# Cross-attention's weighted sum with the values held in the array, in two 64-column groups

## The chip, the cores and the metric

The kernel runs on one core of a Trainium2 chip. The time is the device time of one execution in microseconds; the median of three runs of the kernel before is 921.52 us (921.2 to 922.39).

## The reference

The reference is one decoder layer in float32 over a batch of 32 sequences of 112 tokens, width 256: self-attention with 16 heads of 16, cross-attention with 4 query heads of 64 and one key/value head over 375 context rows, and a mixture of 8 experts of which each token takes one. Only cross-attention is touched:

```
q = rope(q) * HEAD_DIM ** (-0.5)        # 112 tokens, 4 heads of 64
k = rope(k)                             # 375 context rows, one head of 64
probs  = softmax(where(mem_mask, q k^T, MASK_FILL), axis=-1)
enc    = einsum('BKGTS,BSKH->BTKGH', probs, v)       # 112 x (4 x 64)
x      = x + einsum('BTNH,NHD->BTD', enc, out_w)
```

## The kernel before

**Stages.** The attention part works on one batch element ("sample") at a time and is pipelined by hand over samples. The program of each engine is an explicit list (`iteration`), the same 36 times over (i = -1 to 34, with parts left out at both ends): iteration i works on sample S = i+1 in self-attention's scores, on C = i in self-attention's output and cross-attention's projections, on L = i-1 in cross-attention's softmax and output, on R = i-2 and Q = i-3 in the router. Thirty iterations (i = 1 to 30) have both S and L. No scheduler chooses the order: each engine takes its list in order and waits on semaphores. After the attention part, the tokens are gathered by expert and 35 tiles of 128 rows go through the experts; that part is not touched.

**Cross-attention of a sample.** TensorE writes the scores transposed, keys on partitions (three tiles of 125 keys, `KT = 3`, `KP = 125`), 4 x 112 = 448 columns of heads and tokens (L530), and adds minus the row maximum from `neg_diagx` (L534). ScalarE takes the exponential of each key tile into `probx` (125 x 448, L836). Those column groups lie as (n, u, t): head n + 2u. Then `cross_pv` (L577) forms, for each of the four heads, the output with tokens on partitions: the stationary operand is `probx` (125 keys x 112 tokens), the moving one `vx` (125 keys x 65: 64 values and a column of ones, which gives the softmax denominator). These are 12 matmuls in float32, recorded as 24, and they fill `pvx_ps` (112 x 4 x 65). VectorE takes the reciprocal of four denominators (L1057) and multiplies (L1060, 112 x 256) into `enc`. TensorE turns `enc` (`enc_turn`, two transposes through the helper `turn`, L409), ScalarE copies the result (`enc_copy`, L762) into `encT`, and `out_proj` (L590) multiplies by `wo`.

**The order around it.** TensorE: ... self_max(S, 0) (L482), x2_turn(C) (L409), self_max(S, 1) (L482), **cross_pv(L)** (L577), self_scores(S) (L513), self_shift(S, 0) (L519), q_proj(C) (L466), **enc_turn(L)**, k_turn(C) (three transposes, L409, then L429), self_shift(S, 1), out_proj(L) (L590), q_turn(C), x3_turn(R), v(S) ... VectorE: q_expand(S) (L1007), apply2(C) (L974), stats1(N), self_max(S, 0) and (S, 1) (L1033), **cross_enc(L)** (L1057, L1060), k_rope(C) (L1106 to L1113), q_rope(C) (L1019 to L1028), apply1(N), cross_out(L) (L1119), the router. GpSimd: diagx(L) (L1356), rstd2(C) (L1318, L1320), scatter(Q) (an indirect DMA, L1367), diag(S) (L1347, two selects), rstd1(N), rstd_ctx(S) (L1337, L1339), rstd3(L). self_scores(S) waits for both L1033 reductions, k_turn(C) for the last instruction of k_rope(C), self_shift for the selects of diag(S). ScalarE: exponentials of L, squares(S), x2_copy(C), the copies of the context's keys and values (L805, L812; the values wait for cross_pv of the sample before), self_exp(S, 0), **enc_copy(L)**, k_copy(C), self_exp(S, 1) ...

Of the kernel before, what the change touches and what calls it, by code (L numbers as in the profile page):

```python
# [15 lines left out]
P = 128  # L16
# [21 lines left out]
HQ = 4  # L38
HV = 32
VG = H // HQ  # L40
R = GD + 1
GP = G // 2
GW = GP * T

# [30 lines left out]
def decoder(nc, a, out):  # L75
    with ExitStack() as ctx:
# [77 lines left out]
        pvT = carve(P, [VG, T])  # L154
        kxT = carve(P, [S + KT])
        qxT = carve(P, [GP * T])
        vx = carve(KP, [KT, R])
        mask_rows = carve(P, [S], U8)
        mask_add = carve(P, [S + KT], BF16)
        first_row = carve(P, [2], BF16)  # L160
# [12 lines left out]
        kra = carve(KP, [KT, GD])  # L173
        krb = carve(KP, [KT, GD])
        krot = carve(KP, [KT, 2, GD])
        enc = carve(T, [D])
        encT = carve(P, [KC, T])

        stats = carve(T, [3, 6])
        mv = carve(T, [3, 2])  # L180
# [2 lines left out]
        ssm = carve(KP, [KT])  # L183
        rc = carve(KP, [KT])
        den = carve(T, [H])
        denx = carve(T, [G])

        taken = [EARLY]

# [51 lines left out]
        x2T_ps = xT_ps  # L241
        q_ps = b4[0:T, 0:D]
        qxT_ps = b4[:, 0:GW]
        pvx_ps = b5[0:T, 0:G * R].rearrange("p (g r) -> p g r", g=G)
        encT_ps = b5[:, 0:KC * T].rearrange("p (k t) -> p k t", k=KC)
        out_ps = b5[0:T, 0:D]
        qk_ps = b6[:, 0:4 * T].rearrange("p (k t) -> p k t", k=4)
        v_ps = b6[0:T, 0:D]
# [18 lines left out]
        def s(name):  # L267
            if name not in S_:
# [3 lines left out]
        names = ["ld_const", "ld_w", "ld_x", "ld_ctxn", "ld_ctxT", "ld_mask", "ld_early", "ld_late",  # L272
                 "ones_ready", "weights_ready", "setup_dve", "setup_pe", "setup_pool", "setup_act",
                 "pe_xT", "pe_x2T", "pe_qk", "pe_v", "pe_q", "pe_smax", "pe_qT", "pe_xmax", "pe_sexp", "pe_x3T",
                 "pe_xexp", "wlog_pe", "wlog_dve", "pe_pv", "pe_logit", "pe_xpv", "pe_pvT", "pe_kv", "pe_encT", "pe_kT", "pe_out",
                 "act_xT", "act_x2T", "act_kT", "act_v", "act_qT", "act_sexp", "act_x3T", "act_xexp",
                 "act_sq", "act_kxT", "act_pvT", "act_encT",
                 "dve_qexp", "dve_rope", "dve_x3", "dve_smax", "dve_xmax", "dve_x1", "dve_bn2", "dve_bn1", "dve_bn3",
                 "dve_st2", "dve_st1", "dve_st3", "dve_xn2", "dve_xn1", "dve_enc", "dve_logit", "dve_krope",
                 "act_vx", "act_kraw", "dve_x2", "c_rope", "c_krope", "c_x1", "c_enc",  # L280
                 "pool_v1", "pool_r1", "pool_v2", "pool_r2", "pool_v3", "pool_r3", "pool_vc", "pool_rc", "pool_D",
                 "pool_Dx", "act_mask",
                 "gate_max", "gate_diff", "gate_cand", "gate_best", "gate_onehot", "act_gate", "pe_count", "dve_place",
                 "c_place", "meta_ready", "meta_sent", "row_sent", "g_table", "empty_ready", "empty_sent",
                 "setup_norm", "c_setup", "c_table", "c_pool", "ld_bias", "ld_b2", "f_ms",
# [7 lines left out]
        def plain(eng):  # L293

            eng.nop(nofuse=True)
# [110 lines left out]
        def _(pe):  # L406
            def turn(dst, src, rows, cols):
                plain(pe)
                return pe.transpose(dst, src, ident[0:rows, 0:rows])  # L409
# [159 lines left out]

            def cross_pv(b, C_on):  # L570

                pe.wait_ge(Z["act_xexp"], KT * (b + 1))
                pe.wait_ge(Z["dve_x1"], b + 2 if C_on else b + 1)
                for g in range(G):
                    at = GW * (g % 2) + T * (g // 2)
                    for t in range(KT):
                        mm = pe.matmul(pvx_ps[:, g, :], probx[:, t, at:at + T], vx[:, t, :],  # L577
                                       start=(t == 0), stop=(t == KT - 1))
                mm.then_inc(Z["pe_xpv"], 1)

            def enc_turn(b):
                pe.wait_ge(Z["dve_enc"], b + 1)
                for c in range(KC):
                    mm = turn(encT_ps[:, c, :], enc[:, P * c:P * c + P], T, P)
                mm.then_inc(Z["pe_encT"], 1)

            def out_proj(b):
                pe.wait_ge(Z["act_encT"], b + 1)
                for c in range(KC):
                    mm = pe.matmul(out_ps, encT[:, c, :], wo[:, c, :], start=(c == 0), stop=(c == KC - 1))  # L590
                mm.then_inc(Z["pe_out"], 1)
# [26 lines left out]
            def iteration(i, N_on=True, S_on=True, C_on=True, L_on=True, R_on=True, Q_on=True):  # L618
                N, S, C, L, R, Q = i + 2, i + 1, i, i - 1, i - 2, i - 3
                if L_on:  # L620
                    cross_max(L, 1, C_on)
                if C_on:
                    self_pv(C, 0)
                if C_on:
                    self_pv(C, 1)
                if Q_on:
                    router_count(Q)
                if S_on:
                    qk(S)
# [22 lines left out]
                if L_on:  # L652
                    enc_turn(L)
# [105 lines left out]
        def _(act):  # L759

            def copy(dst, src):
                return act.activation(dst, src, ACT.Copy)  # L762
# [74 lines left out]
                                   U[t % 2][0:KP, :, GW * (t // 2):GW * (t // 2) + GW], ACT.Exp,  # L837
                                   bias=kxT[0:KP, S + t:S + t + 1], scale=GD ** -0.5).then_inc(Z["act_xexp"], 1)

            def enc_copy(b):  # L840
                act.wait_ge(Z["pe_encT"], b + 1)
                act.wait_ge(Z["pe_out"], b)
                copy(encT[:], encT_ps).then_inc(Z["act_encT"], 1)

            def k_copy(b):
                act.wait_ge(Z["pe_kT"], b + 1)
                act.wait_ge(Z["pe_xexp"], KT * b)
# [14 lines left out]
            def iteration(i, N_on=True, S_on=True, C_on=True, L_on=True, R_on=True, Q_on=True):  # L862
# [20 lines left out]
                    ctx_v_copy(C)  # L883
                if S_on:
                    self_exp(S, 0)
                if L_on:
                    enc_copy(L)
                if C_on:
                    k_copy(C)
                if S_on:  # L890
# [72 lines left out]
        def _(dve):  # L963
# [90 lines left out]

            def cross_enc(b):
                dve.wait_ge(Z["pe_xpv"], b + 1)
                dve.reciprocal(denx[:].unsqueeze(2), pvx_ps[:, :, GD:R]).then_inc(Z["c_enc"], 1)  # L1057
                dve.wait_ge(Z["c_enc"], b + 1)
                dve.wait_ge(Z["pe_encT"], b)
                dve.tensor_tensor(enc[:].rearrange("p (g d) -> p g d", g=G), pvx_ps[:, :, 0:GD],  # L1060
                                  denx[:].unsqueeze(2).to_broadcast([T, G, GD]), ALU.mult).then_inc(Z["dve_enc"], 1)

            def gate_max(b):
                dve.wait_ge(Z["pe_logit"], b + 1)
# [111 lines left out]
            dve.memset(vx[:, :, GD:R], 1.0)  # L1176
# [136 lines left out]
        def _(pool):  # L1313
# [38 lines left out]
            def diagx(b):  # L1352
# [5 lines left out]
                                   [[0, G], [1, T]], ALU.is_equal, 0.0, base=0, channel_multiplier=-1)\  # L1358
                    .then_inc(Z["pool_Dx"], 1)

            def scatter(b):

                pool.wait_ge(Z["meta_ready"], b + 1)
# [7 lines left out]
            def iteration(i, N_on=True, S_on=True, C_on=True, L_on=True, Q_on=True):  # L1371
                N, S, C, L, Q = i + 2, i + 1, i, i - 1, i - 3
                if L_on:
                    diagx(L)
                if C_on:
                    rstd2(C)
                if Q_on:
                    scatter(Q)
                if S_on:
                    diag(S)  # L1380
                if N_on:
# [119 lines left out]
```

## Time and profile before

| | us |
|---|---|
| median of three runs | 921.52 |
| the profiled execution | 920.49 |
| its span, first to last instruction | 918.7 |
| TensorE busy | 860.9 (94%) |
| weight loads (beside the matmuls) | 715.2 (78%) |
| VectorE busy | 531.0 (58%) |
| ScalarE busy | 456.9 (50%) |
| GpSimd busy | 348.2 (38%) |
| cross_pv's matmuls, L577, 768 records | 84.5 |

Busy is the time in which an engine had at least one instruction under way. The attention part runs to about 637 us of the span and the experts take the rest. Numbers behind L are lines of the kernel; a tensor named arena, mem, bank or pair is one of several views of that memory. In the timeline a row merges neighbouring instructions of one line: start, time from the start of the first to the end of the last, engine, line, operation, output and inputs, how many, and in square brackets the idle time of that engine before it with what ended it.

### The profile page before, as it was taken

The numbers are of one execution on the slowest core, as the hardware profiler recorded it, in microseconds if no ns is written. First come the engines' busy times: TensorE is split into PE (matmuls) and PEld (weight loads), VectorE is DVE, ScalarE is ACT, GpSimd is POOL, SyncE is SP. The second block draws the span as 40 slices with busy tenths as digits, with TensorE's granted clock in tenths as the row PEclk, the third lists the DMA queues.
The fourth block names the chain that finished last, engine by engine and source line by source line (L and its number), as shares of the span: only waits on it lengthen the run. The fifth ranks groups of instructions, "written<-read, shape, count | busy, mean of one in ns | idle before, by whom it ended". The sixth has DMA issues, their size and how long they took to land.

```text
span 918.7 us, 25433 instructions
## 1 busy us (share of the span) xinstructions
PE 860.9 (94%) x7413; PEld 715.2 (78%) x7414; DVE 531.0 (58%) x1596; ACT 456.9 (50%) x1317; POOL 348.2 (38%) x495
## 2 busy tenths in 40 slices
PE   3799999999999999999999999974999999999993
PEld 2477778777877787778777877753899999999993
DVE  3567777877887787778777877744122222222221
ACT  1446555655565555555555555531354454454451
POOL 2333433443344334433443344321234434334431
PEclk9999999999999999999999999985999999999998
DMA  5223333343333333422222224331211111111110
GB/s 150 84 73 90 92 97 81 88 93 94 81 88 96 91 81 88 101 63 58 66 67 52 58 66 95 139 136 28 87 52 49 54 53 53 53 47 47 52 53 9
DMA packets 37915, 69.13 MB, mean 75 GB/s; under 512 B 11442, under 2 KB 23201, under 8 KB 37506
## 3 DMA queue, kind: packets, MB, share of 16 engines
q1 hardware_dynamic: 31826, 55.93, 23.0%
q0 software_dynamic: 6064, 12.89, 4.7%
q8 instruction: 13, 0.21, 0.1%
q14 instruction: 12, 0.10, 0.0%
HBM read 57.25 MB, written 12.46 MB: 76 GB/s over the span
## 4 chain that ended last, share of the span: by engine, by line
PE 91%; DVE 3%; issue 2%; ACT 1%; DMA 1%; POOL 1%; ACTq 0%; SPq 0%; DVEq 0%; POOLq 0%
PE pair L719 14%; PE bank L729 13%; PE bank L577 9%; PE bank L409 7%; PE bank L453 6%; PE pair L513 6%; PE pair L530 5%; PE bank L418 4%; PE bank L590 3%; PE pair L519 3%; PE bank L560 3%; PE pair L534 3%; PE bank L460 3%; PE bank L466 3%; PE pair L482 2%
## 5 line engine op out<-in xcount | busy, mean ns | idle before, releaser
L762 ACT ACTIVATE arena<-bank 128x224 f32<-128x224 f32 (+2 forms) x323 | 122.5, 390 | 142.8 <-PE bank L453 46.9
L719 PEld LDWEIGHTS pair<-arena 128*128 128x128 f32 x1120 | 130.4, 192 | 3.5 <-ACT arena L762 1.8
L719 PE MATMUL pair<-arena 128*128 128x128 f32 x1120 | 130.9, 276 | 1.3 <-ACT arena L762 1.3
L729 PE MATMUL bank<-mem,arena 128*128 x560 | 126.8, 380 | 1.5 <-ACT arena L941 1.5
L729 PEld LDWEIGHTS bank<-mem,arena 128*128 128x128 f32 x560 | 103.8, 190 | 14.4 <-issue 1.9
L941 ACT ACTIVATE arena<-pair,arena 128x128 f32<-128x128 f32 x280 | 76.0, 382 | 59.6 <-PE bank L729 57.9
L1318 POOL TENSOR_SCALAR arena<-arena 112x1 f32<-112x1 f32 x96 | 19.9, 207 | 221.0 <-DVE arena L970 218.4
L409 PE MATMUL bank<-ident,arena 112*128 112x112 f32 (+2 forms) x546 | 86.1, 272 | 14.5 <-DVE arena L974 10.8
L836 ACT ACTIVATE probx<-pair,arena 125x448 f32<-125x448 f32 x96 | 57.3, 631 | 74.3 <-PE pair L534 74.3
L1257 DVE COPY arena<-mem 128x1024 f32 x35 | 24.3, 694 | 114.4 <-PE pair L719 113.4
L823 ACT ACTIVATE mem<-pair 112x896 f32<-112x896 f32 x64 | 58.6, 917 | 55.3 <-PE pair L519 55.3
L577 PE MATMUL bank<-arena,probx 125*112 125x65 f32 x768 | 84.5, 268 | 0.8 <-ACT probx L836 0.8
L409 PEld LDWEIGHTS bank<-ident,arena 112*128 112x128 f32 (+2 forms) x546 | 64.3, 144 | 25.5 <-issue 16.0
L577 PEld LDWEIGHTS bank<-arena,probx 125*112 125x112 f32 x768 | 80.0, 182 | 3.2 <-ACT probx L836 1.4
L1347 POOL TENSOR_SCALAR_AFFINE_SELECT mem<-arena 112x896 bf16<-112x896 f32 x64 | 64.5, 1008 | 44.1 <-DVE arena L1033 24.5
L1417 POOL DMA_INDIRECT arena<-x_rows,index x35 | 33.7, 962 | 109.8 <-DVE index_r L1271 93.6
L762 ACT ACTIVATE arena<-mem 128x1024 f32 x35 | 37.0, 1057 | 75.5 <-PE pair L719 70.2
L1320 POOL TENSOR_TENSOR arena<-arena,neghalf 112x1 f32<-112x1 f32 x96 | 69.0, 719 | 8.0
L453 PE MATMUL bank<-arena,mem 128*128 128x112 f32 x512 | 66.4, 284 | 1.8 <-ACT arena L762 1.8
L1033 DVE TENSOR_REDUCE arena<-pair 112x8 f32<-112x896 f32 x64 | 66.9, 1088 | 0.5 <-PE pair L482 0.5
L453 PEld LDWEIGHTS bank<-arena,mem 128*128 128x128 f32 x512 | 61.4, 196 | 2.6 <-ACT arena L762 2.1
L513 PE MATMUL pair<-mem,arena 64*112 64x448 f32 x256 | 59.5, 586 | 3.7 <-DVE arena L1033 3.7
(141 smaller groups left out, 1514.8 us busy)
## 6 DMA issues: line engine op xcount, KB each, us to landing
arena<-in_ctx SPq DMA_DIRECT2D x32, 375.0 KB
ctxT<-in_ctxT SPq DMA_DIRECT2D x32, 375.0 KB, 3.1
mem<-in_w SPq DMA_DIRECT2D x20, 512.0 KB, 8.1
mem<-in_w SPq DMA_DIRECT2D x2, 3072.0 KB, 14.0
mem<-in_x SPq DMA_DIRECT2D x32, 112.0 KB, 7.3
x_rows<-arena SPq DMA_DIRECT2D x32, 112.0 KB, 1.9
x_rows<-mem SPq DMA_DIRECT2D x32, 112.0 KB, 1.9
arena<-in_b SPq DMA_DIRECT2D x1, 1024.0 KB, 5.4
```

What stands on the lines that cost most here:

```text
L409: return pe.transpose(dst, src, ident[0:rows, 0:rows])
L453: mm = pe.matmul(qk_ps[:, o, :], wqk[:, c, P * o:P * o + P], xnT[:, c, :], start=(c == 0), stop=(c == KC - 1))
L513: pe.matmul(V[c][0:T, n, 0:HQ * T], kT[rows, c, :], qexp[c][rows, :, :], start=True, stop=False)
L577: mm = pe.matmul(pvx_ps[:, g, :], probx[:, t, at:at + T], vx[:, t, :], start=(t == 0), stop=(t == KT - 1))
L719: mm = pe.matmul(hT_ps[odd][:, k, :], w1_now[:, c, P * k:P * k + P], xsT[:, c, :], start=(c == 0), stop=(c == KC - 1))
L729: mm = pe.matmul(y_ps, hidT[:, k, :], w2[:, e, FC + k, :], start=(k == 0), stop=(k == FC - 1))
L762: return act.activation(dst, src, ACT.Copy)
L823: act.activation(prob[:, HC * c:HC * c + HC, :].rearrange("p (a h) t -> p a (h t)", a=2), V[c][0:T, :, 0:4 * T], ACT.Exp, scale=HD ** -0.5 ...
L941: g = act.activation(hidT[:, k, :], hT_ps[odd][:, k, :], ACT.Gelu, bias=b1_now[:, k:k + 1])
L1033: dve.tensor_reduce(nm[:, HC * c:HC * c + HC].rearrange("p (a h) -> p a h", a=2), V[c][0:T, :, 0:4 * T].rearrange("p a (h t) -> p a h t", ...
L1320: pool.tensor_tensor(rs[:, n, 1:2], rs[:, n, 0:1], neghalf[0:T, 0:1], ALU.pow).then_inc(Z[r], 1)
L1347: pool.affine_select(neg_diag[:, HC * c:HC * c + HC, :], nm[:, HC * c:HC * c + HC].unsqueeze(2).to_broadcast([T, HC, T]), [[0, HC], [1, T] ...
```

## The change

The roles of the operands of `cross_pv` are swapped. `vx` (125 keys x 64 values) is stationary and `probx` moves, 224 columns (two heads) at a time. The matmul for n = 0 writes PSUM partitions 0 to 63 and the one for n = 1 partitions 64 to 127, each in its own 64 columns of the array. The result lies with (head n, value) on partitions and (u, token) along the row, which is the layout in which out_proj wants `encT`. So the turn and its copy on ScalarE go. The column of ones in `vx` goes too: GpSimd adds the three key tiles of `probx` into `probs` (125 x 448; two additions), and a matmul with a stationary 125 x 64 matrix of ones sums that over the keys, which puts the denominators on all 64 partitions of each group. VectorE takes the reciprocal of the 128 x 224 denominators and multiplies 128 x 224. On GpSimd scatter(Q) goes ahead of rstd2(C), and prob_sum(L) stands behind rstd2(C), ahead of diag(S). `cross_pv` waits for the exponentials tile by tile. `out_proj` changes only in the semaphore it waits for.

```diff
             def cross_pv(b, C_on):
-                pe.wait_ge(Z["act_xexp"], KT * (b + 1))
                 pe.wait_ge(Z["dve_x1"], b + 2 if C_on else b + 1)
-                for g in range(G):
-                    at = GW * (g % 2) + T * (g // 2)
-                    for t in range(KT):
-                        mm = pe.matmul(pvx_ps[:, g, :], probx[:, t, at:at + T], vx[:, t, :],
-                                       start=(t == 0), stop=(t == KT - 1))
+                for t in range(KT):
+                    pe.wait_ge(Z["act_xexp"], KT * b + t + 1)
+                    for n in range(2):
+                        pe.matmul(pvx_ps[GD * n:GD * n + GD, :, :], vx[:, t, :], probx[:, t, GW * n:GW * n + GW],
+                                  start=(t == 0), stop=(t == KT - 1))
+                pe.wait_ge(Z["pool_sum"], b + 1)
+                for n in range(2):
+                    mm = pe.matmul(denx_ps[GD * n:GD * n + GD, :, :], ones_x, probs[:, GW * n:GW * n + GW],
+                                   start=True, stop=True)
                 mm.then_inc(Z["pe_xpv"], 1)
-            def enc_turn(b):
+            def out_proj(b):
                 pe.wait_ge(Z["dve_enc"], b + 1)
-                for c in range(KC):
-                    mm = turn(encT_ps[:, c, :], enc[:, P * c:P * c + P], T, P)
-                mm.then_inc(Z["pe_encT"], 1)
...
-            def enc_copy(b):
-                act.wait_ge(Z["pe_encT"], b + 1)
-                act.wait_ge(Z["pe_out"], b)
-                copy(encT[:], encT_ps).then_inc(Z["act_encT"], 1)
...
             def cross_enc(b):
                 dve.wait_ge(Z["pe_xpv"], b + 1)
-                dve.reciprocal(denx[:].unsqueeze(2), pvx_ps[:, :, GD:R]).then_inc(Z["c_enc"], 1)
+                dve.reciprocal(rden, denx_ps).then_inc(Z["c_enc"], 1)
                 dve.wait_ge(Z["c_enc"], b + 1)
-                dve.wait_ge(Z["pe_encT"], b)
-                dve.tensor_tensor(enc[:].rearrange("p (g d) -> p g d", g=G), pvx_ps[:, :, 0:GD],
-                                  denx[:].unsqueeze(2).to_broadcast([T, G, GD]), ALU.mult).then_inc(Z["dve_enc"], 1)
+                dve.wait_ge(Z["pe_out"], b)
+                dve.tensor_tensor(encT, pvx_ps, rden, ALU.mult).then_inc(Z["dve_enc"], 1)
...
+            def prob_sum(b):
+
+                pool.wait_ge(Z["pe_xpv"], b)
+                pool.wait_ge(Z["act_xexp"], KT * b + 2)
+                plain(pool)
+                pool.tensor_tensor(probs, probx[:, 0, :], probx[:, 1, :], ALU.add).then_inc(Z["pool_c"], 1)
+                pool.wait_ge(Z["pool_c"], b + 1)
+                pool.wait_ge(Z["act_xexp"], KT * b + 3)
+                pool.tensor_tensor(probs, probs, probx[:, 2, :], ALU.add).then_inc(Z["pool_sum"], 1)
...
                 if L_on:
                     diagx(L)
-                if C_on:
-                    rstd2(C)
                 if Q_on:
                     scatter(Q)
+                if C_on:
+                    rstd2(C)
+                if L_on:
+                    prob_sum(L)
                 if S_on:
                     diag(S)
```

## Rows read from the trace of the kernel before

**Rows 1.** Busy time by stretch: span, then busy time of each engine (instructions), granted clock
```profile
64.00:592.00 528.00, 526.59 (x5079) 416.35 (x5080) 408.17 (x1199) 294.88 (x835) 219.88 (x344) 1.00 0.33 84
592.00:637.00 45.00, 31.08 (x215) 23.50 (x213) 21.12 (x90) 13.00 (x36) 7.35 (x14) 0.74 0.25 86
```

**Rows 2.** The chain that ended last, by engine
```profile
PE 91%; DVE 3%; issue 2%; ACT 1%; DMA 1%; POOL 1%; ACTq 0%; SPq 0%; DVEq 0%; POOLq 0%
```

**Rows 3.** Timeline, TensorE, one iteration from cross_pv to the next
```profile
401.90 2.57 PE L577 MATMUL bank<-arena,probx 125*112 125x65 f32 x24
404.41 1.76 PE L513 MATMUL pair<-mem,arena 64*112 64x448 f32 x8
407.38 0.68 PE L409 MATMUL bank<-ident,arena 112*128 112x112 f32 x5
420.20 2.57 PE L577 MATMUL bank<-arena,probx 125*112 125x65 f32 x24
```

**Rows 4.** Timeline, TensorE: matmuls in tiles of the array, and what follows them
```profile
411.94 0.97 PE L560 MATMUL bank<-mem,arena 112*32 112x112 f32 x32
415.35 1.03 PE L530 MATMUL pair<-arena 64*125 64x224 f32 x8
416.30 0.60 PE L534 MATMUL pair<-neg_diagx,ones 112*125 112x224 bf16 x4
418.15 0.65 PE L530 MATMUL pair<-arena 64*125 64x224 f32 x4
418.73 0.41 PE L534 MATMUL pair<-neg_diagx,ones 112*125 112x224 bf16 x2
```

**Rows 5.** Timeline, VectorE, same iteration, from self_max to q_rope
```profile
401.42 2.09 DVE L1033 TENSOR_REDUCE arena<-pair 112x8 f32<-112x896 f32 x2
404.51 0.18 DVE L1057 RECIPROCAL arena<-bank 112x4 f32<-112x4 f32 x1 [1.00 <-PE bank L577]
404.73 0.42 DVE L1060 TENSOR_TENSOR arena<-bank,arena 112x256 f32<-112x256 f32 x1
405.07 0.35 DVE L1106 TENSOR_TENSOR arena<-arena 125x192 f32<-125x192 f32 x1
405.80 0.56 DVE L1113 TENSOR_TENSOR arena<-arena 125x384 f32<-125x384 f32 x1
407.58 0.43 DVE L1019 TENSOR_TENSOR arena<-bank,arena 112x256 f32<-112x256 f32 x1 [1.23 <-PE bank L466]
```

**Rows 6.** Groups by shape, 270 to 540 us: busy, mean ns, idle before
```profile
L1048 DVE RECIPROCAL arena<-bank 112x16 f32<-112x16 f32 x14 | 3.6, 258 | 0.1
L1057 DVE RECIPROCAL arena<-bank 112x4 f32<-112x4 f32 x15 | 2.7, 183 | 15.0 <-PE bank L577 15.0
L1098 DVE RECIPROCAL meta<-gsum 112x1 f32<-112x1 f32 x14 | 2.3, 163 | 0.0
L1356 POOL TENSOR_SCALAR_AFFINE_SELECT neg_diagx<-arena 112x448 bf16<-112x448 f32 x14 | 8.2, 587 | 41.6 <-DVE arena L1041 41.6
```

**Rows 7.** Timeline, GpSimd and ScalarE, around cross_pv
```profile
400.55 1.18 POOL L1367 DMA_INDIRECT sorted_m<-meta,slot_i  x1 [0.26 <-issue]
400.87 0.63 ACT L836 ACTIVATE probx<-pair,arena 125x448 f32<-125x448 f32 x1 [0.86 <-PE pair L534]
402.66 1.97 POOL L1347 TENSOR_SCALAR_AFFINE_SELECT mem<-arena 112x896 bf16<-112x896 f32 x2 [0.93 <-DVE arena L1033]
```

**Rows 8.** Timeline, iteration 0: GpSimd's selects meet k_rope
```profile
35.77 3.58 POOL L1347 TENSOR_SCALAR_AFFINE_SELECT mem<-arena 112x896 bf16<-112x896 f32 x2 [2.69 <-issue]
37.28 1.22 DVE L1113 TENSOR_TENSOR arena<-arena 125x384 f32<-125x384 f32 x1
```

**Rows 9.** Timeline, the last iterations: a wait on k_rope, and the last sample
```profile
606.73 0.51 PE L409 MATMUL bank<-ident,arena 125*128 125x125 f32 x3 [0.81 <-DVE arena L1113]
618.33 4.74 PE L577 MATMUL bank<-arena,probx 125*112 125x65 f32 x24 [0.81 <-ACT probx L836]
624.95 2.05 PE L590 MATMUL bank<-wo,arena 128*112 128x256 f32 x4 [0.45 <-ACT arena L762]
```

More of the change, by code:

```diff
@@ L40 @@
 VG = H // HQ
-R = GD + 1
 GP = G // 2
@@ L156, in decoder @@
         qxT = carve(P, [GP * T])
-        vx = carve(KP, [KT, R])
+        vx = carve(KP, [KT, GD])
+        ones_x = carve(KP, [GD])
         mask_rows = carve(P, [S], U8)
@@ L175, in decoder @@
         krot = carve(KP, [KT, 2, GD])
-        enc = carve(T, [D])
-        encT = carve(P, [KC, T])
+        encT = carve(P, [GP, T])
+        rden = carve(P, [GP, T])
+        probs = carve(KP, [G * T])
         stats = carve(T, [3, 6])
@@ L185, in decoder @@
         den = carve(T, [H])
-        denx = carve(T, [G])
         taken = [EARLY]
@@ L243, in decoder @@
         qxT_ps = b4[:, 0:GW]
-        pvx_ps = b5[0:T, 0:G * R].rearrange("p (g r) -> p g r", g=G)
-        encT_ps = b5[:, 0:KC * T].rearrange("p (k t) -> p k t", k=KC)
+        pvx_ps = b5[:, 0:GW].rearrange("p (u t) -> p u t", u=GP)
+        denx_ps = b5[:, GW:2 * GW].rearrange("p (u t) -> p u t", u=GP)
         out_ps = b5[0:T, 0:D]
@@ L274, in decoder @@
                  "pe_xT", "pe_x2T", "pe_qk", "pe_v", "pe_q", "pe_smax", "pe_qT", "pe_xmax", "pe_sexp", "pe_x3T",
-                 "pe_xexp", "wlog_pe", "wlog_dve", "pe_pv", "pe_logit", "pe_xpv", "pe_pvT", "pe_kv", "pe_encT", "pe_kT", "pe_out",
+                 "pe_xexp", "wlog_pe", "wlog_dve", "pe_pv", "pe_logit", "pe_xpv", "pe_pvT", "pe_kv", "pe_kT", "pe_out",
                  "act_xT", "act_x2T", "act_kT", "act_v", "act_qT", "act_sexp", "act_x3T", "act_xexp",
-                 "act_sq", "act_kxT", "act_pvT", "act_encT",
+                 "act_sq", "act_kxT", "act_pvT",
                  "dve_qexp", "dve_rope", "dve_x3", "dve_smax", "dve_xmax", "dve_x1", "dve_bn2", "dve_bn1", "dve_bn3",
@@ L281, in decoder @@
                  "pool_v1", "pool_r1", "pool_v2", "pool_r2", "pool_v3", "pool_r3", "pool_vc", "pool_rc", "pool_D",
-                 "pool_Dx", "act_mask",
+                 "pool_Dx", "pool_c", "pool_sum", "act_mask",
                  "gate_max", "gate_diff", "gate_cand", "gate_best", "gate_onehot", "act_gate", "pe_count", "dve_place",
@@ L570, in cross_pv @@
             def cross_pv(b, C_on):
-                pe.wait_ge(Z["act_xexp"], KT * (b + 1))
                 pe.wait_ge(Z["dve_x1"], b + 2 if C_on else b + 1)
-                for g in range(G):
-                    at = GW * (g % 2) + T * (g // 2)
-                    for t in range(KT):
-                        mm = pe.matmul(pvx_ps[:, g, :], probx[:, t, at:at + T], vx[:, t, :],
-                                       start=(t == 0), stop=(t == KT - 1))
+                for t in range(KT):
[7 more added lines that the diff above has]
+                                   start=True, stop=True)
                 mm.then_inc(Z["pe_xpv"], 1)
-            def enc_turn(b):
+            def out_proj(b):
                 pe.wait_ge(Z["dve_enc"], b + 1)
-                for c in range(KC):
-                    mm = turn(encT_ps[:, c, :], enc[:, P * c:P * c + P], T, P)
-                mm.then_inc(Z["pe_encT"], 1)
-            def out_proj(b):
-                pe.wait_ge(Z["act_encT"], b + 1)
                 for c in range(KC):
@@ L651, in iteration @@
                     q_proj(C)
-                if L_on:
-                    enc_turn(L)
                 if C_on:
@@ L885, in iteration @@
                     self_exp(S, 0)
-                if L_on:
-                    enc_copy(L)
                 if C_on:
@@ L1175, in _ @@
             dve.memset(v1[:, :, HD:HD + 1], 1.0)
-            dve.memset(vx[:, :, GD:R], 1.0)
+            dve.memset(ones_x, 1.0)
             dve.memset(neghalf[:], -0.5)
@@ L1374, in iteration @@
                     diagx(L)
+                if Q_on:
+                    scatter(Q)
                 if C_on:
                     rstd2(C)
-                if Q_on:
-                    scatter(Q)
+                if L_on:
+                    prob_sum(L)
                 if S_on:
```

## Prediction

> **What bounds the kernel now.** I read the busy times by stretch first. In the 528 us of steady attention TensorE is busy for 526.6 us at the full granted clock, VectorE for 408, ScalarE for 295, GpSimd for 220 [rows 1]; the chain that ended last lies on PE for 91% [rows 2]. So TensorE is the bound, with no slack at all, and what it saves counts until one of the other engines makes it wait. How far that goes can't be read from shares, so the rest rests on the timeline of one iteration. From one cross_pv to the next it takes 420.20 - 401.90 = 18.30 us [rows 3], and thirty iterations have both cross_pv(L) and the self-attention scores of S behind it.
>
> Within it, two waits matter once TensorE is faster. self_scores (L513) waits for the two reductions of L1033, which end at 401.42 + 2.09 = 403.51 [rows 5]; TensorE comes at 404.41 [rows 3], so that wait has 0.9 us of slack. k_turn waits for k_rope (L1106 to L1113), which ends at 405.80 + 0.56 = 406.36 [rows 5]. k_turn's transposes are the last three of the five that start at 407.38 and end 0.68 later; with 0.27 us for the last one alone, an estimate from that row, starts lie 0.10 apart, so k_turn starts at 407.58 [rows 3]: 1.2 us of slack.
>
> **The change, part by part.**
>
> *TensorE, values and denominators.* Removed: the 24 records of L577, from 401.90 to the start of L513 at 404.41, 2.51 us [rows 3]. Added: six matmuls of 224 float32 columns and two more for the denominators, in four pairs of column groups. Do the two of a pair run side by side? Matmuls on two halves of the array's rows do: L530 with 8 records (four matmuls of 224 columns) reaches its follower L534 in 416.30 - 415.35 = 0.95 us, and with 4 records in 418.73 - 418.15 = 0.58 [rows 4], so a pair costs 0.37, as much as one matmul alone would at 4 cycles per column (224 x 4 / 2.4 GHz = 0.37). For column groups the row is L560: 32 records (16 matmuls of 112 columns on 32-column groups) in 0.97 us [rows 4], where 16 matmuls one after another at half of 0.37 would take 3.0. So column groups overlap too, four ways there; I take two ways for 64. Four pairs then take 0.95 + 2 x 0.37 = 1.69 us to the next start, and their last result is there after 1.03 + 2 x 0.38 = 1.79. self_scores could start at 401.90 + 1.69 = 403.59; the reductions allow it from about 403.57. Gain 0.82, with that wait used up.
>
> *TensorE, the turn.* Two transposes at 0.10 go: 0.20. ScalarE's copy goes as well; ScalarE is busy 295 of 528 us, and that is worth nothing by itself. If nothing else waited, k_turn would start at 403.59 + (407.38 - 404.41) = 406.56, which is 1.02 earlier than now.
>
> *VectorE.* The reciprocal grows from 112x4 to 128x224. No row has that size. From one to 16 elements it takes 163, 183 and 258 ns [rows 6]: (258 - 183) / 12 = 6.25 ns for each element more, where L1060 takes 0.42 us for 256, below 1.7 ns each. At 6.25 ns: 0.158 + 224 x 0.00625 = 1.56 us. Bounds: 0.4 us (an ordinary pass like L1060) and 2.1 us (a third above the slope). I take 1.56, since three rows lie on one line. The multiplication shrinks by an eighth, 0.03 us. Now the path: the last denominator at 401.90 + 1.79 = 403.69; VectorE starts 0.04 later (404.51 against 401.90 + 2.57 now), at 403.73, and is free since 403.51. Reciprocal to 405.29, 0.04 to the multiplication, 0.34 - 0.03 to the start of k_rope (404.73 to 405.07 now) at 405.64, k_rope 406.36 - 405.07 = 1.29 to 406.93 [rows 5]. From k_rope's end to a transpose that waits for it: an iteration near the end has that wait, L1113 to L409 [rows 9]; I take 0.15. k_turn starts at 407.08 against 407.58: **0.50 us saved**, and TensorE, there at 406.56, waits 0.5 us in k_turn. Behind k_turn is the whole rest of TensorE's list, so its start is what counts. q_rope now begins at 406.9 and not at 407.58 [rows 5], 0.65 earlier, so q_turn, which moves by 0.50, is not late. out_proj has its operand at 405.7, long before.
>
> *GpSimd.* Two additions of 125x448. No row shows an addition of two long inputs there. Nearest: the select of 112x448, one input, 0.59 us [rows 6]. Without some 0.2 of start that is 0.9 ns per element; with two inputs read one after the other 0.2 + 448 x 1.75 ns = 0.98 us. Bounds 0.59 and 1.8 (three times the select). I take 1.0. The first addition takes the place in which the indirect DMA was, at 400.55 [rows 7]: to 401.55. The second needs the third exponential, 400.87 + 0.63 = 401.50 [rows 7]: 401.65 to 402.65. The denominators' matmuls come fourth, at about 401.90 + 0.1 + 3 x 0.37 = 403.1, so the sum is ready 0.3 us ahead with its signal. Cost 0, hidden behind the six value matmuls. Queued behind it is diag(S), whose selects start at 402.66 [rows 7], when the maximum comes: delayed by 0.1 at most, and self_shift wants them at 405.3 and 407.5. Behind it rstd1, rstd_ctx and rstd3 have microseconds of slack. scatter's indirect DMA moves ahead of rstd2, into time in which GpSimd waits for VectorE: 0. SP's queue sees nothing.
>
> Does the addition collide with VectorE? In iteration 0 GpSimd's two selects took 3.58 us together instead of 1.97 [rows 7, 8] while k_rope's additions with two SBUF inputs ran, and L1113 took 1.22 instead of 0.56 [rows 5, 8]. So the two block one another. At 400.5 to 402.7, however, VectorE is in normalization and reductions from PSUM (L1033 from 401.42) [rows 5], none with two SBUF inputs; and in the new order diag(S) ends at about 404.7, before k_rope begins at 405.64. I count nothing, up to 0.7 per iteration if they do meet.
>
> The Trainium skill, "GPSIMD Engine Reference", section "Elementwise — side-by-side cycle accounting", speaks against putting an addition there: about 2.6 cycles per element at 1.2 GHz with two inputs. By it 448 elements take 0.97 us, an estimate from that page; my sum holds by it, but with 0.2 us more of start the 0.3 of cover is nearly gone.
>
> **Sum.** 30 x 0.50 = 15.0 us. The two iterations after that have no S: in the first TensorE has gaps and the longer reciprocal costs up to 1. In the last the clock is halved; L577 takes 4.74 us there and out_proj follows 1.9 us behind its end [rows 9]. Four pairs at double price take about 3.4, the reciprocal adds 1.4, turn and copy save about 1: a gain near 1. Together I put 0.5, within 1.5 either way. Span 918.7 - 15.5 = 903.2; the execution 920.49 - 15.5 = 905.0; the median of the runs lies 1.0 above that execution: **906.0 us**.
>
> **Rivals.**
> - *The additions on GpSimd are late* (other side). TensorE stands at the denominators' matmuls, the last of the block, and behind it VectorE's reciprocal, k_rope and k_turn all move. With d for one addition the second ends at 400.65 + 2d; k_turn is hit from d = 1.2 on, and the saving is gone when it is 0.5 late, d = 1.45. Each 0.1 more costs 2 x 0.1 x 30 = 6 us. At d = 1.7: 0.5 per iteration lost, 936. For: two inputs, and the mutual blocking of rows 8. Against: no such VectorE work at that moment, and the select's 0.59.
> - *The reciprocal is dearer or k_rope is held up.* At 2.0 us the saving is 0.50 - 0.46 = 0.04: 920, no change. The same follows if GpSimd work gets between k_rope's additions. For: the slope rests on at most 16 elements. The Trainium skill, "VectorE: DVE Perf Modes", section "First, the fixed hardware budget", has the reciprocal iterate with a repeat count of 8. If that is 8 cycles at 0.96 GHz per element, an estimate, it gives 2.02 us; the slope of rows 6 is 6.
> - *The reciprocal is cheap.* At 0.4 to 1.0 us k_turn's wait falls away; then TensorE's own 1.02 comes through, 31 us: 890. Against: rows 6.
> - *64-column groups run one after the other.* Eight matmuls at 0.37 and 0.2: 3.2 us, 1.5 more than above. Then k_turn starts 1.5 - 0.5 = 1.0 later than now: 951. Against: L560.
>
> **Chances.** Forecast (900 to 911) 0.42; cheap reciprocal (885 to 900) 0.14; dearer reciprocal or held-up k_rope (911 to 924) 0.17, half of it still faster; late additions 0.21, of which some end below the time before; groups in turn 0.06. A measurement of this kernel tells about 0.2%, 1.8 us, from no change. Faster by more than that: 0.42 + 0.14 + 0.09 + 0.03 = 0.68; within it 0.08; slower 0.24. The range leaves out the cheapest reciprocal (0.04) and the worst of late additions and serial groups (0.14): 888 to 930. The likeliest case alone gives 900 to 911.
>
> **What would show it.** In the changed profile: cross_pv has 16 records, in pairs that start together, and about 1.7 us to the next start of L513 (else column groups are in turn). RECIPROCAL with 128x224 takes 1.56 us. Both GpSimd additions take about 1.0, and the second ends before the third pair of cross_pv; if TensorE's idle time before the last pair is put down to POOL, that rival holds. TensorE has an idle time of about 0.5 us ahead of k_turn, put down to VectorE's L1113, and is no longer busy for all of the steady stretch. The period of an iteration is 17.8 us. A period at or above 18.3, or an idle time that is somewhere else, makes the prediction wrong.

## The result, and the profile after

The changed kernel takes 919.99 us (median of 8 runs, 917.15 to 921.25) against 921.36 us before (median of 8, 919.95 to 922.98): the ratio is 0.9975, 95% interval 0.9964 to 0.9985. The forecast was 906.0 us, 15.5 less; 1.4 to 2.3 us came, so the gain is real but small, and the forecast of a clear gain was wrong by its size. The profiled execution's span is 915.8 us, 918.7 before.

By stretch (span, busy times of PE, PEld, DVE, ACT and POOL with instructions, granted clock, DMA share, GB/s) and in the chain that ended last, the changed kernel shows:

```profile
64.00:592.00 528.00, 505.64 (x4802) 368.93 (x4794) 467.29 (x1202) 286.04 (x809) 260.11 (x403) 1.00 0.35 84
592.00:637.00 45.00, 26.59 (x181) 17.76 (x180) 25.90 (x95) 10.81 (x31) 12.53 (x18) 0.71 0.25 86
PE 67%; DVE 16%; issue 12%; DVEq 1%; POOL 1%; DMA 1%; ACT 0%; ACTq 0%; SPq 0%; POOLq 0%
```

Against [rows 1], TensorE fell from 526.6 to 505.6 busy us in the same 528, and VectorE rose from 408 to 467. Against [rows 2], PE's share of the chain fell from 91% to 67%. TensorE does less work, as foreseen, and now waits. The timeline of the changed kernel says for what (start, time, engine, line, operation; idle time before it in brackets):

```profile
398.46 0.57 POOL L1307 TENSOR_TENSOR arena<-arena,neghalf 112x1 f32<-112x1 f32 x1
399.01 1.12 POOL L1353 TENSOR_TENSOR arena<-probx 125x448 f32<-125x448 f32 x1
399.13 1.16 DVE L962 TENSOR_SCALAR arena<-mem,arena 112x256 f32 x1
400.31 0.98 POOL L1356 TENSOR_TENSOR arena<-arena,probx 125x448 f32<-125x448 f32 x1 [0.17 <-ACT probx L831]
400.44 0.39 PE L409 MATMUL bank<-ident,arena 112*128 112x112 f32 x2 [0.53 <-DVE arena L962]
...
401.10 1.36 PE L576 MATMUL bank<-probx,arena 125*64 125x224 f32 x12
402.29 0.55 PE L580 MATMUL bank<-arena 125*64 125x224 f32 x4
402.91 1.55 DVE L1045 RECIPROCAL arena<-bank 128x224 f32<-128x224 f32 x1
403.05 1.76 PE L513 MATMUL pair<-mem,arena 64*112 64x448 f32 x8 [0.22 <-DVE arena L1021]
...
405.52 0.56 DVE L1100 TENSOR_TENSOR arena<-arena 125x384 f32<-125x384 f32 x1
406.23 0.51 PE L409 MATMUL bank<-ident,arena 125*128 125x125 f32 x3
...
421.16 1.55 DVE L1045 RECIPROCAL arena<-bank 128x224 f32<-128x224 f32 x1
```

The period is 421.16 - 402.91 = 18.25 us, 18.30 before [rows 3]. The third row is what to see. L962 is `norm_apply`; here it is apply2(C), which VectorE starts when GpSimd has finished rstd2(C), in the first row. It takes 1.16, and it begins 0.12 us after GpSimd's first addition (second row) and ends at 400.29, 0.16 us after that addition ends at 400.13. x2_turn(C) on TensorE (fifth row) needs its result and stands idle for 0.53 us, ahead of cross_pv. The delay also runs through stats1 and the two reductions, so self_scores (L513) waits once more. In the kernel before, the end of rstd2, apply2 and x2_turn look like this:

```profile
399.74 0.55 POOL L1320 TENSOR_TENSOR arena<-arena,neghalf 112x1 f32<-112x1 f32 x1
400.39 0.41 DVE L974 TENSOR_SCALAR arena<-mem,arena 112x256 f32 x1
401.12 0.41 PE L409 MATMUL bank<-ident,arena 112*128 112x112 f32 x2
```

There apply2 takes 0.41 us and ends at 400.80. A transpose that waits for it starts 0.15 after its end (400.29 to 400.44 in the changed kernel), which would be 400.95; x2_turn starts at 401.12. So that wait had 0.17 us of slack before the change.

### The profile page after: what moved, and what is told of

It reads as the page before. It is cut to its first block, busy times and chain, and to the rows that moved or that the text cites. A ratio compares the mean times of both kernels' runs of the same rounds, so it can differ in the third digit from the quotient of the medians.

```text
span 915.8 us, 24825 instructions
## 1 busy us (share of the span) xinstructions
PE 834.7 (91%) x7093; PEld 660.6 (72%) x7094; DVE 594.4 (65%) x1596; ACT 445.5 (49%) x1285; POOL 394.5 (43%) x559
## 4 chain that ended last, share of the span: by engine, by line
PE 67%; DVE 16%; issue 12%; DVEq 1%; POOL 1%; DMA 1%; ACT 0%; ACTq 0%; SPq 0%; POOLq 0%
PE pair L714 14%; PE bank L724 13%; PE bank L453 6%; PE pair L513 6%; PE bank L409 6%; DVE arena L1021 4%; PE pair L519 3%; PE bank L587 3%; PE bank L560 3%; PE bank L460 3%; DVE arena L955 3%; PE bank L466 3%; DVE mem L995 2%; PE pair L500 2%; DVE arena L1038 1%
## 5 line engine op out<-in xcount | busy, mean ns | idle before, releaser
L757 ACT ACTIVATE arena<-bank 128x224 f32<-128x224 f32 (+4 forms) x291 | 111.0, 393 | 155.1 <-PE bank L453 46.9
L409 PE MATMUL bank<-ident,arena 112*128 112x112 f32 (+2 forms) x482 | 79.5, 273 | 33.1 <-DVE arena L962 27.1
L409 PEld LDWEIGHTS bank<-ident,arena 112*128 112x128 f32 (+2 forms) x482 | 55.7, 145 | 53.0 <-issue 48.8
L1305 POOL TENSOR_SCALAR arena<-arena 112x1 f32<-112x1 f32 x96 | 18.0, 188 | 153.6 <-DVE arena L958 150.9
L513 PE MATMUL pair<-mem,arena 64*112 64x448 f32 x256 | 59.4, 585 | 9.7 <-DVE arena L1021 9.3
L1021 DVE TENSOR_REDUCE arena<-pair 112x8 f32<-112x896 f32 x64 | 66.8, 1086 | 0.0
L962 DVE TENSOR_SCALAR arena<-mem,arena 112x256 f32 (+1 forms) x96 | 62.5, 651 | 6.2 <-POOL arena L1307 6.0
L1029 DVE TENSOR_REDUCE arena<-pair 112x2 f32<-112x750 f32 x64 | 57.1, 935 | 5.4 <-issue 5.4
L1343 POOL TENSOR_SCALAR_AFFINE_SELECT neg_diagx<-arena 112x448 bf16<-112x448 f32 x32 | 18.7, 585 | 96.8 <-DVE arena L1029 79.7
```

Of the source, the lines that this page charges most:

```text
L513: pe.matmul(V[c][0:T, n, 0:HQ * T], kT[rows, c, :], qexp[c][rows, :, :], start=True, stop=False)
L962: dve.tensor_scalar(dst[:], x[:, b, :], mv[:, n, 0:1], rs[:, n, 1:2], ALU.subtract, ALU.mult)\
L1021: dve.tensor_reduce(nm[:, HC * c:HC * c + HC].rearrange("p (a h) -> p a h", a=2), V[c][0:T, :, 0:4 * T].rearrange("p a (h t) -> p a h t", ...
```

## The experiments

Periods in the table are means over the same 24 iterations of each trace, from the starts of the first L1021 (L1033 before) of each; by it the kernel before has 18.32 and the changed one 18.27. The kernel before was timed again with each set of experiments; its medians lie between 920.7 and 922.5, and each ratio is to the one of the same set.

| kernel | period, us | time, us | ratio to before (95%) |
|---|---|---|---|
| before | 18.32 | 920.7 to 922.5 | |
| changed | 18.27 | 919.99 | 0.9975 (0.9964 to 0.9985) |
| x1, additions wait for apply2 | 18.11 | 914.6 | 0.992 (0.990 to 0.994) |
| x2, no additions | 17.79 | 902.7 | 0.981 (0.977 to 0.984) |
| x8, x2 and a copy for the reciprocal | 17.35 | 887.6 | 0.964 (0.962 to 0.966) |
| x6, a fill for the first addition | 17.79 | 904.3 (one run) | |
| x7, before with the additions | 18.80 | 937.2 | 1.016 (1.014 to 1.019) |
| x11, x7 waiting for apply2 | 18.32 | 922.6 | 1.000 (0.999 to 1.001) |
| x5, scatter back behind rstd2 | 18.81 | 936.0 | 1.015 (1.013 to 1.017) |
| x9, denominators on TensorE | 18.53 | 929.4 | 1.009 (1.007 to 1.011) |
| x4, x1 and k_rope ahead | 18.57 | 925.9 | 1.005 (1.003 to 1.006) |
| x10, x1 and v ahead of k_turn | 18.47 | 926.7 | 1.004 (1.003 to 1.006) |

**x1: the additions wait for apply2.**

```diff
             def prob_sum(b):
+                pool.wait_ge(Z["dve_xn2"], b + 2 if C_on else b + 1)
                 pool.wait_ge(Z["pe_xpv"], b)
```

> The changed kernel, but GpSimd's first addition waits for apply2 (dve_xn2). Theory 1 (collision): in the changed kernel apply2 (TENSOR_SCALAR 112x256 on VectorE) takes 1.16 us instead of 0.41, because it begins 0.12 us after GpSimd's first addition and both want the same access to SBUF; the 0.75 us goes straight into VectorE's chain of stats1, the two reductions, and self_scores. With the wait apply2 is back at 0.41 and the additions run beside normalization and the reductions from PSUM: period of an iteration about 17.8 us instead of 18.25, some 13 us faster than the changed kernel, 906 to 908. Rival (VectorE's longer work): what holds the changed kernel is the reciprocal's 1.4 us more in VectorE's list, and the collision is hidden: period stays 18.2, 918 to 921. Second rival: the later additions are now waited for by TensorE ahead of the denominators (sum ready at about the time the third pair ends): then up to 0.3 us per iteration is given back, 912.

It is the fastest kernel here that computes the whole reference, 914.6 us. In the direction it bears the collision out. In size the first theory is wrong (906 to 908), and so, by 2.6 us, is the 912 of the second rival; but the period of 18.11 is the 17.8 of the theory and the 0.3 of that rival together. Its timeline, around cross_pv:

```profile
414.07 0.42 DVE L962 TENSOR_SCALAR arena<-mem,arena 112x256 f32 x1
414.70 1.14 POOL L1354 TENSOR_TENSOR arena<-probx 125x448 f32<-125x448 f32 x1 [0.74 <-DVE arena L962]
415.57 1.35 PE L576 MATMUL bank<-probx,arena 125*64 125x224 f32 x12
416.00 0.98 POOL L1357 TENSOR_TENSOR arena<-arena,probx 125x448 f32<-125x448 f32 x1 [0.16 <-POOL arena L1354]
417.03 0.20 PEld L580 LDWEIGHTS bank<-arena 125*64 125x64 f32 x4 [0.51 <-POOL arena L1357]
```

apply2 is back at 0.42. But GpSimd stood still for 0.74 us, the sum is ready only at 416.98, and L580, the denominators' matmuls, starts 1.46 us behind L576 and not 1.19 as in the changed kernel. So 0.27 us per iteration goes back, as the second rival said.

**x2: no additions.**

```diff
-                pool.tensor_tensor(probs, probx[:, 0, :], probx[:, 1, :], ALU.add)
+                pool.tensor_tensor(probs[:, 0:1], probx[:, 0, 0:1], probx[:, 1, 0:1], ALU.add)
...
-                pool.tensor_tensor(probs, probs, probx[:, 2, :], ALU.add)
+                pool.tensor_tensor(probs[:, 0:1], probs[:, 0:1], probx[:, 2, 0:1], ALU.add)
...
+            dve.memset(probs, 1.0)
```

> The changed kernel with GpSimd's two additions cut to one column each and the denominators taken from a constant tile of ones (the softmax denominators are left out, so the output is not the reference's). All matmuls, the long reciprocal and the multiplication stay. Theory 1: apply2 takes 0.41 us, nothing waits for GpSimd, period about 17.8, 905 to 908; the difference to the changed kernel, 13 us, is the whole cost of the additions. Rival (the reciprocal holds it): within 3 us of the changed kernel.

Period 17.79, where the forecast had 17.8 for the whole change. The time of 902.7 is 2 us below the range expected here. In the period, everything but the additions costs what the sum said, and the additions cost 0.48 us per iteration; 30 x 0.48 is 14.4 us, while the medians differ by 17.3. The rows of its TensorE, from cross_pv to k_turn:

```profile
410.32 1.36 PE L576 MATMUL bank<-probx,arena 125*64 125x224 f32 x12
411.50 0.55 PE L580 MATMUL bank<-arena 125*64 125x224 f32 x4
412.00 1.76 PE L513 MATMUL pair<-mem,arena 64*112 64x448 f32 x8
415.43 0.51 PE L409 MATMUL bank<-ident,arena 125*128 125x125 f32 x3 [0.29 <-DVE arena L1100]
```

What is left between the two numbers lies behind the steady iterations. These are the 116 us from the start of the first L1033 (L1021 in x2) of the last such iteration, in the kernel before and in x2 (columns as in [rows 1]):

```profile
584.23:700.23 116.00, 94.07 (x653) 81.61 (x654) 42.18 (x152) 44.47 (x131) 32.81 (x41) 0.85 0.22 69
569.55:685.55 116.00, 93.17 (x649) 78.78 (x650) 47.38 (x157) 45.20 (x132) 34.29 (x46) 0.88 0.22 71
```

The mean granted clock there is 0.85 before and 0.88 in x2, and from the start of that stretch to the end it takes 334.5 and 330.5 us (0.85 and 333.1 us in the changed kernel, 0.90 and 327.1 in x8, 0.79 and 339.2 in x7). So most of the difference between 30 periods and the whole time lies there, and the clock goes with it. No experiment changes that part alone, and what moves the clock in it stays open. Below, the argument goes by the periods.

**x6: what holds apply2.** The first addition becomes a fill of the same tile, which reads nothing.

```diff
-                pool.tensor_tensor(probs, probx[:, 0, :], probx[:, 1, :], ALU.add).then_inc(Z["pool_c"], 1)
+                pool.memset(probs, 1.0).then_inc(Z["pool_c"], 1)
```

> The changed kernel with GpSimd's first addition replaced by a fill of the same 125x448 tile, which writes SBUF and reads nothing (the first two key tiles are left out of the denominators, so the output is not the reference's). It asks what apply2 is held by. If apply2 takes both of the paths that VectorE shares with GpSimd, reading and writing, it waits for the fill too: it begins behind the fill's start and ends just after the fill's end, longer than 0.41 us by what is left of the fill. If only GpSimd's reading holds it, apply2 takes 0.41 us beside the fill.

```profile
410.27 0.46 POOL L1353 MEMSET arena<- 125x448 f32 x1
410.41 0.47 DVE L962 TENSOR_SCALAR arena<-mem,arena 112x256 f32 x1
```

The fill ends at 410.73 and apply2 at 410.88, 0.15 behind it; with the addition it was 0.16 behind. So an instruction of GpSimd that only writes holds this one too: the first of the two cases expected. The fill is so short that only 0.06 us are lost, and the period is that of x2. It also shows that the second addition, which stays in this kernel beside stats1 and the reductions, costs nothing.

**x7 and x11: the additions alone, in the kernel before.** `prob_sum`, for which the next sample's exponentials wait, and the new order of GpSimd's list (x7); the same with x1's wait (x11).

> The kernel before with one part of the change alone: GpSimd's two additions, with the same order of its list as in the changed kernel; nothing uses their result but that the next sample's exponentials wait for it. Theory 1 (collision): apply2 takes about 1.15 us here as well; VectorE's two reductions end 0.75 us later, and self_scores, which had 0.9 us of slack, starts at most 0.1 us later: 921 to 925. So the same collision costs nothing where that slack was there, and all of it once TensorE's saving has used the slack up. Rival (the additions cost time by themselves, through GpSimd's list): some 20 us slower, 940.

> The kernel before with the two additions, which by themselves cost it 16 us (937), but now waiting for apply2. If the 16 us were the collision alone (apply2 late, x2_turn on TensorE waits 0.5 us for it in front of cross_pv), this is back at 920 to 922. If the additions also cost through GpSimd's list (the selects of diag(S) later), it stays some us slower.

x7 came out at 937.2, where the theory said 921 to 925. Its timeline:

```profile
409.12 1.13 POOL L1368 TENSOR_TENSOR arena<-probx 125x448 f32<-125x448 f32 x1
409.24 1.16 DVE L976 TENSOR_SCALAR arena<-mem,arena 112x256 f32 x1
410.55 0.38 PE L410 MATMUL bank<-ident,arena 112*128 112x112 f32 x2 [0.54 <-DVE arena L976]
```

The collision is the same. What I had wrong was who waits: not self_scores first, with its 0.9 us of slack, but x2_turn(C), which stands ahead of cross_pv on TensorE and has next to none. It waits 0.54 us; the period grows by 0.48, 14.4 us in 30 iterations, of a loss of 16.6. The rival's 940 comes nearer to the time, but x11 rules its mechanism out: with the wait, 922.6 against 922.5, and the period is 18.32 in both. In the kernel before, the additions, the moved scatter and the later selects are free; where the first addition lies against apply2 is not.

**x5: the scatter back behind rstd2.**

> The changed kernel, but GpSimd's indirect DMA goes back behind rstd2, ahead of the additions. The additions then begin some 1.2 us later, behind apply2's start. Theory 1: apply2 is back near 0.41 us (0.75 saved), but the second addition ends about 1.0 us later, some 0.3 to 0.5 us after TensorE wants the denominators' matmuls: period 17.9 to 18.2, 910 to 918, with an idle time on TensorE put down to GpSimd. Rival (the order of the scatter is what made room, the collision is nothing): slower than the changed kernel, 925 or more.

936.0: above the theory's range. apply2 is at 0.41 again, since the indirect DMA (408.36, 1.18 us) now begins behind it, but the sum is late:

```profile
409.72 1.36 PE L576 MATMUL bank<-probx,arena 125*64 125x224 f32 x12
410.88 0.98 POOL L1356 TENSOR_TENSOR arena<-arena,probx 125x448 f32<-125x448 f32 x1 [0.16 <-POOL arena L1353]
411.91 0.60 PE L580 MATMUL bank<-arena 125*64 125x224 f32 x4 [0.83 <-POOL arena L1356]
412.55 1.56 DVE L1045 RECIPROCAL arena<-bank 128x224 f32<-128x224 f32 x1 [1.23 <-PE bank L580]
```

L580 starts 2.19 us behind L576, 1.0 later than in x2, and all of it reaches k_turn: 17.79 + 1.0 = 18.8. My expectation had put the sum's lateness at half of that. The rival in it (the collision is nothing) gave the same time for another reason, which the rows exclude.

**x8: a copy for the reciprocal.**

```diff
-                dve.reciprocal(rden, denx_ps).then_inc(Z["c_enc"], 1)
+                dve.tensor_copy(rden, denx_ps).then_inc(Z["c_enc"], 1)
```

> The run without additions (period 17.77 us), with the 128x224 reciprocal replaced by a plain copy of the same shape (the division by the denominators is left out, so the output is not the reference's). The forecast's sum had k_turn held back by the 1.56 us reciprocal, at 0.5 us per iteration. By it: the copy takes about 0.4 us, k_turn starts as early as TensorE gets there, period 17.3, 888 to 891. Rival: period stays 17.8, since self_scores or something behind it holds the iteration.

```profile
404.64 0.39 DVE L1045 COPY arena<-bank 128x224 f32<-128x224 f32 x1 [0.16 <-PE bank L580]
407.51 0.49 PE L409 MATMUL bank<-ident,arena 125*128 125x125 f32 x3
```

The copy takes 0.39 us, and k_turn no longer waits. The period is 17.35, the time 887.6, just below the range expected. So the reciprocal costs 0.44 us per iteration where it is, about what the sum had (0.5).

**x9: the denominators on TensorE.**

```diff
+                pe.wait_ge(Z["act_xexp"], KT * b + KT)
+                for t in range(KT):
+                    for n in range(2):
+                        mm = pe.matmul(denx_ps[GD * n:GD * n + GD, :, :], ones_x, probx[:, t, GW * n:GW * n + GW],
+                                       start=(t == 0), stop=(t == KT - 1))
...
-                for n in range(2):
-                    mm = pe.matmul(denx_ps[GD * n:GD * n + GD, :, :], ones_x, probs[:, GW * n:GW * n + GW],
-                                   start=True, stop=True)
```

> The changed kernel without any GpSimd work on the denominators: TensorE sums them itself, six matmuls of ones over the three key tiles instead of two over their sum, ahead of the values. Two more pairs, 0.75 us of TensorE. Apply2 is at 0.41. The last matmul of the block comes 2.55 us behind its start and not 1.8, and the reciprocal, k_rope and k_turn follow it: period 17.77 + 0.75 = 18.5 us, 923 to 927, slower than the kernel before. Rival (the reciprocal's place does not matter, TensorE is the bound): block 2.44 against 1.69 for the saving of 1.02, period 18.05, 912.

```profile
408.13 1.35 PE L576 MATMUL bank<-probx,arena 125*64 125x224 f32 x12
409.32 1.30 PE L581 MATMUL bank<-probx,arena 125*64 125x224 f32 x12
410.56 1.76 PE L513 MATMUL pair<-mem,arena 64*112 64x448 f32 x8
```

L576 here are the denominators' matmuls, L581 those of the values. The block takes 410.56 - 408.13 = 2.43 us to the next start, 0.75 more than in x2, and the period is 18.53, 0.74 above x2: the two pairs of matmuls go through whole, since the reciprocal follows the block. The time, 929.4, is 2 us above the range.

**x4 and x10: two attempts at the 0.5 us in k_turn.** x4 puts k_rope ahead of cross_enc on VectorE, x10 puts v(S) ahead of k_turn on TensorE, both on top of x1.

> The kernel of the first run here (wait for apply2), and on VectorE k_rope(C) goes ahead of cross_enc(L). Then k_turn no longer stands behind the 1.55 us reciprocal. Theory 1: TensorE's whole saving of 1.0 us per iteration comes through, period about 17.3 us, 890 to 893; k_turn shows no idle time for VectorE, and q_rope, now behind the reciprocal, ends at about the same time as before. If the reciprocal were harmless where it is, this gives the same time as the first run.

> The kernel whose additions wait for apply2 (period 18.10 us, 914.6), and on TensorE v(S), 0.87 us of matmuls that need nothing of k_rope, goes ahead of k_turn(C). The 0.47 us in which TensorE waited at k_turn for the reciprocal and k_rope is then filled. By the forecast's mechanism the period falls to 17.6 us and the time to 899 to 903. Rival: another wait (q_turn for q_rope, or the values' copy on ScalarE) takes its place, and it stays within 5 us of 914.6.

Both came out some 11 to 12 us slower than x1, so both expectations were wrong, the rival of x10 too. In x4, k_rope lands on GpSimd's selects of diag(S):

```profile
409.35 2.04 POOL L1334 TENSOR_SCALAR_AFFINE_SELECT mem<-arena 112x896 bf16<-112x896 f32 x2
409.95 0.60 DVE L1093 TENSOR_TENSOR arena<-arena 125x192 f32<-125x192 f32 x1 [0.34 <-ACT arena L800]
410.48 1.03 DVE L1094 TENSOR_TENSOR arena<-arena 125x96 f32<-125x96 f32 x1
414.22 1.12 PE L587 MATMUL bank<-wo,arena 128*112 128x256 f32 x4 [0.29 <-DVE arena L1048]
415.50 0.62 PE L409 MATMUL bank<-ident,arena 112*128 112x112 f32 x4 [0.16 <-DVE arena L1016]
```

L1094 takes 1.03 us instead of 0.25 and L1093 0.60 instead of 0.35. That is the blocking of [rows 8], which I had in front of me. VectorE loses 1.0 us there, and two waits follow on TensorE: out_proj (L587) for the multiplication behind the reciprocal, and q_turn (L409) for q_rope, which stands behind both. Counted from the start of self_scores, k_turn starts 0.46 us earlier than in x1, out_proj 0.03 earlier, and q_turn 0.38 later. So the first wait takes back what k_turn gained, and the second is most of the loss. In x10 k_turn's wait is filled, but the v(S) that was moved had covered another latency: between x3_turn and router_logits TensorE now waits for ScalarE's copy.

```profile
415.14 0.56 PE L602 MATMUL bank<-arena 128*112 128x8 f32 x4 [0.45 <-ACT arena L757]
PEld bank L602 <- ACT arena L757: 21.4, 32, 0.8
```

The second row is from its list of waits (total, times, longest): 21.4 us of the weight loads' queue, 14 of them also of TensorE's matmuls.

## Why the prediction was wrong, step by step

- *The bound, and the slack of self_scores and k_turn.* Right as far as it goes: 528 us of full TensorE became 506, and both waits appeared where they were named. What was missing is x2_turn's wait for apply2. I listed the waits behind cross_pv and left out the one ahead of it, which with 0.17 us of slack is the tightest.
- *Values and denominators in column groups.* Right. 16 records; L576 to L513 takes 412.00 - 410.32 = 1.68 us in x2, 1.69 foreseen.
- *The reciprocal.* Right: 1.55 us, 1.56 foreseen from three short rows [rows 6]. Both rivals on its price fall.
- *k_turn behind k_rope.* Right in size: x2's period of 17.79 and x8's of 17.35 are the 17.8 and, within 0.07, the 17.3 of the sum.
- *GpSimd's additions.* 1.12 and 0.98 us, 1.0 taken. The start was wrong: I gave the first one the indirect DMA's place at 400.55 [rows 7], 0.16 behind the start of apply2. In the changed list it follows rstd2 with no gap (L1307 ends at 399.03, L1353 starts at 399.01 by the records), and rstd2's end is what releases apply2. GpSimd's own next instruction is there at once, VectorE a signal later, so the addition went first in all 31 iterations that have both, and apply2 took 1.14 to 1.21 us in each. Even at 400.55 it would have begun while apply2 ran (400.39 to 400.80), which the step below did not see.
- *Does the addition collide with VectorE?* **This is the step that failed.** The prediction said "none with two SBUF inputs" and counted nothing. apply2 has one long input in SBUF, and it was blocked in full: 0.75 us longer. Counted from the L530 matmuls ahead (398.57 in the changed kernel, 408.26 in x2), cross_pv starts 0.47 us later than in x2, self_scores 0.74 and k_turn 0.49. The difference shrinks at k_turn because TensorE, being late, waits only 0.2 us there for the reciprocal and k_rope, and not 0.46 as in x2. So the collision costs 0.48 us per iteration, half of what TensorE saved (18.32 - 17.35 = 0.97), and the reciprocal takes most of the rest, as foreseen. The prediction did name a bound, "up to 0.7 per iteration if they do meet", and the cost lies within it; but it stood in no rival and had no chance of its own. Its sign of being wrong, an idle time somewhere else, is what came: the 0.53 us at x2_turn.
- *Sum and rivals.* The time fell into the range of "the reciprocal is dearer or k_rope is held up" (911 to 924), and no step of that rival happened: the reciprocal kept its price, and L1093 to L1100, the lines of k_rope in the changed kernel, kept theirs. The number fell there by chance. A time within a rival's range is no evidence for the rival. The late additions were absent in the changed kernel (the second ends at 401.29, TensorE wants it at 402.29) and became real in x1 and x5, where apply2 no longer waited. The 0.5 us (within 1.5) for the iterations behind the steady ones was too small: x2's span is 18.7 us shorter than before, of which 30 x 0.53 are 15.9, and 2.8 are left, in the stretch in which the granted clock differs too (see x2).

How could apply2 have been seen? The trace before has two VectorE scalings of the same kind, SBUF to SBUF, during the setup. In its groups (times: least, median, most in ns):

```profile
L1190 DVE TENSOR_SCALAR wxq<-wxq,small x2: 349/352/354, 22.4 to 22.9; 128x256 f32<-128x256 f32 x2
L1191 DVE TENSOR_SCALAR arena<-arena,small x2: 281/282/282, 22.7 to 23.2; 128x128 f32<-128x128 f32 x2
```

128 elements more cost 70 ns, 0.55 ns each, while VectorE's multiplications with an input in PSUM, L1060 and L1021, take 425 and 282 ns for 256 and 128, 1.1 each. So I infer that a scaling from SBUF to SBUF goes at double rate, two elements at a time, and something must carry the second. apply2's 415 ns alone, divided by 256, hid that behind its fixed cost. The ends of the held scalings fit: 256 elements at 0.55 ns are 0.14 us (an estimate from the two rows), and apply2 ends 0.15 to 0.16 us after GpSimd's instruction. At 1.1 ns it would have needed 0.28. The Trainium skill, "SBUF — State Buffer", section "Who interferes with whom", names `tensor_scalar` among the operations that can take the pair of paths shared with GpSimd, and says that whoever starts first holds it for the whole instruction. This trace agrees: 1.16 against 0.41 us, and x6 shows the same end, 0.15 us behind GpSimd's, for a fill that reads nothing. The prediction had looked only for VectorE instructions with two inputs in SBUF, as in [rows 8].

One row of the trace before does not fit "for the whole instruction". In the setup GpSimd is in an instruction on three elements per partition, and L1190 beside it keeps its time:

```profile
22.16 0.88 POOL L1339 TENSOR_TENSOR arena<-arena,neghalf 125x3 f32<-125x3 f32 x1
22.43 0.35 DVE L1190 TENSOR_SCALAR wxq<-wxq,small 128x256 f32<-128x256 f32 x1
```

So a long time of a GpSimd instruction is not by itself enough to hold such a scaling; perhaps this one needs the paths only for a small part of its 0.88 us. Those that did hold it, in these runs, were the addition and the fill of 448 elements per partition. What lies between 3 and 448 was not tried.

What stays open: with the additions ahead of apply2 they cost 0.48 us, behind it (x1) 0.32, since the sum is then late, and a place that costs neither was not found. Nor was apply2 in a form that does not run at double rate tried.

## What to carry to other kernels

Before long work is put on GpSimd, list every VectorE instruction in its window by its operands. Beside those with two inputs in SBUF, count the ones with a single input and the output in SBUF, if they run at double rate, among those it can block; judge the rate from two sizes of a row, never from one. An instruction placed behind the one that releases another engine starts before that other engine does, so check the two against each other first. And when a saving is large against the slack around it, list the waits ahead of the shortened block as well as behind it: here a wait with 0.2 us of slack, two steps ahead of it, took half of the gain.

## What the runs showed of the hardware that was not expected

- VectorE's scaling of 112x256 from SBUF to SBUF, begun 0.12 to 0.14 us behind a GpSimd instruction on 125x448, ends 0.15 to 0.16 us after that one, whether GpSimd reads and writes (addition, 1.12 us) or only writes (fill, 0.46 us). A scaling of 128x256 beside GpSimd's instruction on 125x3 (0.88 us) kept its 0.35 us.
- The blocking of [rows 8] also hits short VectorE instructions: a 125x96 addition of 0.25 us took 1.03 beside the selects (x4). The two selects took 2.04 us there, near their 1.97 of [rows 7], so VectorE alone lost, while in [rows 8] both did.
- VectorE's reciprocal stays on one line from 1 to 224 elements: 163, 183, 258 ns and 1.55 us for 1, 4, 16 and 224, 6.2 ns per element.
- Two 64-column groups with 224 moving float32 columns each run side by side: eight matmuls take 1.68 us to the next start (x2), where eight of 0.37 us one after another would take 3.0.
